# Embedding weights in eight pieces, attention weights behind the first image, probabilities' transfers first, and the search's value in PSUM

### What is the reference?

```python
tn = (t - mu) * rsqrt(var + EPS) * ln_gamma + ln_beta        # t: 196 patches x 3840 terms
h = concat([cls_tok, einsum('bnp,pd->bnd', tn, W) + b])        # 197 tokens x 192
...
q, k, v = (layernorm(h) @ W_qkv + b_qkv)                       # rotary on q and k, 12 heads of 16
h = h + softmax(q k / sqrt(16)) v @ W_out + b_out
...
probs = softmax(layernorm(h) @ switch_w + switch_b); prob_max = max(probs); routes = argmax(probs)
sort_idx = lexsort((-prob_max, routes))                        # rank of a token in its expert
keep = rank < capacity                                         # capacity = int(1.25 * N / 8)
y = where(keep, gelu(xf @ w1[e] + b1[e]) @ w2[e] + b2[e], xf)
out = h + y * prob_max
```

### What does the change do?

The embedding weights come in eight pieces, each of two transfers: 97 partitions with all five shifts and 24 partitions with the first shift alone. Each piece is folded by five instructions on VectorE as it lands. The first image's pixels are loaded ahead of the last two pieces, and the rounding goes to ScalarE. The attention weights are prepared after the first step of the pipeline; the cosine tables are loaded apart from the other constants. Turning the probabilities and writing `pflat` come ahead of the barrier, reading `eb` ahead of the experts' weights. The empty records are written by the sync queue with plain transfers. The tables of rows and experts are computed ahead of the search, which takes 29 steps, is written out without a loop, keeps `took` in PSUM and computes `below` with a scalar operand.

```diff
--- before.py
+++ after.py
-STEPS = 30
+STEPS = 29
...
-        def run_images(eng, step):
+        def run_images(eng, step, prepare=None):
 
 
 
 
             for s in range(-1, 7):
                 step(s, s % 2, s // 2)
+                if s < 0 and prepare is not None:
+                    prepare()
...
-            sp.dma_start(wr[:, :, :, :], wraw).then_inc(S["w_in"], 16)
             sp.dma_start(gb[:, 0, :, :], graw).then_inc(S["g_in"], 16)
-            sp.dma_start(gb[:, 1, :, :], braw).then_inc(S["b_in"], 16)
-            sp.dma_start(cst[:, :], consts).then_inc(S["c_in"], 16)
+            sp.dma_start(gb[:, 1, :, :], braw).then_inc(S["g_in"], 16)
+            sp.dma_start(cst[:, C_MULT:N_CONST], consts[:, C_MULT:N_CONST]).then_inc(S["c_in"], 16)
+            sp.dma_start(cst[:, 0:C_COS], consts[:, 0:C_COS]).then_inc(S["c_in"], 16)
+
+            def embedding(k):
+                sp.dma_start(wr[0:FULL, k, :, :], wraw[0:FULL, k, :, :]).then_inc(S[f"w_in{k}"], 16)
+                sp.dma_start(wr[FULL:KP, k, 0:1, :], wraw[FULL:KP, k, 0:1, :]).then_inc(S[f"w_in{k}"], 16)
+            for k in range(KT - 2):
+                embedding(k)
+            sp.dma_start(xb[:, 0, :, 0:PATCHES], xt[0:1, :, :, :].rearrange("g p k t -> (g p) k t")).then_inc(S["x_in0"], 16)
+            for k in range(KT - 2, KT):
+                embedding(k)
             sp.dma_start(brow0[:, :], tokb.partition_broadcast(P)).then_inc(S["tb_in"], 16)
...
+            sp.dma_start(cst[:, C_COS:C_MULT], consts[:, C_COS:C_MULT]).then_inc(S["cs_in"], 16)
             def image_in(s, p, half):
                 (a, b, m, c, d), (on_a, on_b, on_m, on_c, on_d) = images_of(s)
-                if embeds(s):
+                if embeds(s) and not starts(s):
...
+            def embedding_high():
+
+                for k in range(2):
+                    at = slice(KT // 2 * k, KT // 2 * (k + 1))
+                    act.wait_ge(S["prep"], PREP[f"centre{k}"])
+                    act.activation(wfs[:, 0, at, :], wf[:, at, :], ACT.Copy, scale=SCALE).then_inc(S["wfs_hi"], 1)
+
+            def weights_high():
+
+                act.wait_ge(S["prep"], PREP["wcent"])
+                act.wait_ge(S["ws_in"], 16 * 13)
+                act.activation(wst[:, 0, :], wstage[:, 0, :], ACT.Copy).then_inc(S["wst_hi"], 1)
+                act.activation(wst[:, 2, :], wstage[:, 1, :], ACT.Copy).then_inc(S["wst_hi"], 1)
+                act.activation(wst[64:P, 3, :], wstage[64:P, 2, :], ACT.Copy).then_inc(S["wst_hi"], 1)
...
+                if starts(s):
+                    act.wait_ge(S["x_in0"], 16)
+                    act.activation(xs[:, 0, :, 0:PATCHES], xb[:, 0, :, 0:PATCHES], ACT.Copy).then_inc(S["xs_hi"], 1)
+                    act.activation(xsq[:, :, 0:PATCHES], xb[:, 0, :, 0:PATCHES], ACT.Square).then_inc(S["sq"], 1)
+                    embedding_high()
+                    return
...
+            def bias(k):
+                pe.wait_ge(S[f"w_in{k}"], 32)
+                for n in range(SHIFTS):
+                    rows = KP if n == 0 else FULL
+                    last = pe.matmul(ps[:, 4, 0:D], gb[0:rows, 1, k, n:n + 1].broadcast_to([rows, P]), wr[0:rows, k, n, :],
+                                     start=(k == 0 and n == 0), stop=(k == KT - 1 and n == SHIFTS - 1))
+                return last
+
+            def folded(k):
+                pe.wait_ge(S["prep"], PREP[f"fold{k}"])
+                return pe.matmul(ps[:, 7, 0:D], ones[0:KP, :], wf[:, k, 0:D], start=(k == 0), stop=(k == KT - 1))
+            for k in range(KT - 1):
+                bias(k)
+                if k > 0:
+                    folded(k - 1)
+            folded(KT - 2)
+            folded(KT - 1).then_inc(S["prep_ps"], 1)
+            bias(KT - 1).then_inc(S["prep_ps"], 1)
...
+            def weights():
+
+                pe.wait_ge(S["ws_in"], 16 * 13)
+                for k in range(2):
+                    o, at = ps[:, k, 0:NW // 2], slice(NW // 2 * k, NW // 2 * (k + 1))
+                    pe.matmul(o, ones[:, :], wstage[:, 0, at], start=True, stop=False)
+                    pe.matmul(o, ones[0:64, :], wstage[0:64, 1, at], start=False, stop=True).then_inc(S["prep_ps"], 1)
...
-            dve.wait_ge(S["g_in"], 16)
+            dve.memset(wstage[:, 2, :], 0.0).then_inc(S["prep"], 1)
+            dve.memset(ones[:, :], 1.0).then_inc(S["prep"], 1)
+            dve.memset(near[:, :, :, :], 0.0).then_inc(S["prep"], 1)
+            dve.memset(std1[:, :, :], 0.0).then_inc(S["prep"], 1)
+            dve.wait_ge(S["c_in"], 32)
+            dve.tensor_copy(idh[:, :], ident).then_inc(S["prep"], 1)
+            dve.tensor_copy(trih[:, :], cst[:, C_TRI:C_TRI + P]).then_inc(S["prep"], 1)
+            dve.tensor_copy(code[:, 0, :], cst[:, C_VALID:C_VALID + 2]).then_inc(S["prep"], 1)
+            dve.tensor_copy(wf[:, :, D], cst[0:KP, C_MULT:C_MULT + 1].broadcast_to([KP, KT])).then_inc(S["prep"], 1)
+            dve.wait_ge(S["g_in"], 32)
             for k in range(KT):
...
+                dve.wait_ge(S[f"w_in{k}"], 32)
+                dve.tensor_scalar(wf[:, k, 0:D], wr[:, k, 0, :], gb[:, 0, k, 0:1], None, ALU.mult).then_inc(S["prep"], 1)
+                for n in range(1, SHIFTS):
+                    dve.wait_ge(S["prep"], PREP[f"fold{k}"] - SHIFTS + n)
+                    dve.scalar_tensor_tensor(out=wf[0:FULL, k, 0:D], in0=wr[0:FULL, k, n, :], scalar=gb[0:FULL, 0, k, n:n + 1], in1=wf[0:FULL, k, 0:D],
+                                             op0=ALU.mult, op1=ALU.add).then_inc(S["prep"], 1)
+            dve.wait_ge(S["xs_hi"], 1)
+            dve.tensor_tensor(xs[:, 1, 0:KT // 2, 0:PATCHES], xb[:, 0, 0:KT // 2, 0:PATCHES], xs[:, 0, 0:KT // 2, 0:PATCHES], ALU.subtract).then_inc(S["xs_lo0"], 1)
+            dve.wait_ge(S["prep_ps"], PREP_PS["gs"])
...
+            for k in range(2):
+                at = slice(KT // 2 * k, KT // 2 * (k + 1))
+                dve.scalar_tensor_tensor(out=wf[:, at, 0:D], in0=ps[0:KP, 7, 0:D].unsqueeze(1).broadcast_to([KP, KT // 2, D]),
+                                         scalar=cst[0:KP, C_CENTRE:C_CENTRE + 1], in1=wf[:, at, 0:D], op0=ALU.mult, op1=ALU.add).then_inc(S["prep"], 1)
+            for k in range(2):
+                at = slice(KT // 2 * k, KT // 2 * (k + 1))
+                dve.wait_ge(S["wfs_hi"], k + 1)
+                dve.wait_ge(S["prep"], PREP[f"centre{k}"])
+                dve.scalar_tensor_tensor(out=wfs[:, 1, at, :], in0=wf[:, at, :], scalar=SCALE, in1=wfs[:, 0, at, :],
+                                         op0=ALU.mult, op1=ALU.subtract).then_inc(S["prep"], 1)
...
+            def weights():
+
+                for n in range(2):
+                    at = slice(NW // 2 * n, NW // 2 * (n + 1))
+                    dve.wait_ge(S["prep_ps"], PREP_PS["wsum"] - 1 + n)
+                    for k in range(2):
+                        dve.scalar_tensor_tensor(out=wstage[:, k, at], in0=ps[:, n, 0:NW // 2], scalar=-1.0 / D, in1=wstage[:, k, at], op0=ALU.mult,
+                                                 op1=ALU.add).then_inc(S["prep"], 1)
...
+            sp.wait_ge(S["prow"], 6)
+            sp.dma_start(pflat.rearrange("a i n -> i a n"), prow[:, :, :]).then_inc(S["pf_out"], 16)
             early_done(sp)
             sp.dma_start(c3[:, :], consts3).then_inc(S["c3_in"], 16)
+            sp.wait_ge(S["pf_out"], 16)
+            for e in range(EXPERTS):
+                sp.dma_start(eb[16 * e:16 * e + 16, :, :], pflat.rearrange("a i n -> a (i n)").rearrange("a (c n) -> c a n", c=16)).then_inc(S["eb_in"], 16)
...
             sp.wait_ge(S["padrec"], 1)
             for t in range(2):
                 sp.dma_start(records[DUMMY + t * P:DUMMY + (t + 1) * P, :], padrec[:, :]).then_inc(S["pad_out"], 16)
             for q in range(2):
                 sp.wait_ge(S[f"sc_done{q}"], 16 * IMAGES)
+            sp.wait_ge(S["plan"], PLAN["tails"])
+            for e in range(EXPERTS):
+                end = sp.value_load(tails[0:1, e:e + 1], min_val=0, max_val=DUMMY - PT)
+                for t in range(2):
+                    sp.dma_start(records[bass.ds(end + t * P, P), :], padrec[:, :]).then_inc(S["tail_out"], 16)
+            for e in range(2, EXPERTS):
+                weights(e)
             sp.wait_ge(S["tail_out"], 32 * EXPERTS)
             sp.wait_ge(S["pad_out"], 32)
-            sp.wait_ge(S["plan"], PLAN["tables"])
+            sp.wait_ge(S["plan"], PLAN["cut_cnt"])
...
-            for e in range(EXPERTS):
-                for t in range(2):
-                    pool.indirect_dma_start(records, bass.IndirectOffsetOnAxis(ap=tails[:, t, e:e + 1], axis=0), padrec[:, :],
-                                            None, bounds_check=DUMMY - 1, oob_is_err=False).then_inc(S["tail_out"], 16)
-            pool.wait_ge(S["tail_out"], 32 * EXPERTS)
...
-            pe.drain().then_inc(S["early"], 1)
-            early_done(pe)
             pe.wait_ge(S["pall"], 2 * IMAGES)
+            pe.wait_ge(S["route"], 12 * IMAGES)
```

(179 more changed lines are left out.)

36 lines of the change are left out of this document (8 added, 28 removed).

### Where does the old version spend its time?

How to read it: one execution, slowest core, us unless ns; L and a number is a source line. 1 busy time by engine, 2 the same in 40 slices (tenths; PEclk the granted TensorE clock), 3 DMA queues, 4 the chain that set the end, 5 groups by cost and what they waited for, 6 DMA issues and landing times. The chain is left out here.

```text
span 1957.5 us, 64821 instructions
## 1 busy us (share of the span) xinstructions
PE 1651.1 (84%) x19502; PEld 1277.4 (65%) x19503; DVE 1490.8 (76%) x4064; ACT 1274.8 (65%) x2404; POOL 1369.7 (70%) x2435
## 2 busy tenths in 40 slices
PE   3469999999999999999999999997311499999998
PEld 3346767676767676766676666665211398999997
DVE  4568888888888888888888888887259666666664
ACT  0137777777777777777777777775223377777775
POOL 4246777778777878777777777773467377777775
PEclk9679999999999999999999999998555699999999
DMA  6022232323232222222222222210134111111110
GB/s 144 19 46 62 53 75 52 72 52 72 55 69 56 68 57 67 57 67 58 66 59 65 60 64 61 63 47 14 56 100 143 34 59 55 55 54 50 54 55 22
DMA packets 129935, 119.33 MB, mean 61 GB/s; under 512 B 11311, under 2 KB 123734, under 8 KB 129754
## 3 DMA queue, kind: packets, MB, share of 16 engines
q1 hardware_dynamic: 117490, 97.36, 21.2%
q0 software_dynamic: 12384, 21.21, 3.0%
HBM read 87.40 MB, written 35.59 MB: 63 GB/s over the span
## 5 line engine op out<-in xcount | busy, mean ns | idle before, releaser
L970 DVE TENSOR_REDUCE mx<-ps 128x4 f32<-128x788 f32 x384 | 374.5, 975 | 32.6 <-PE ps L755 19.2
L499 ACT ACTIVATE pt<-ps 128x788 f32<-128x788 f32 x384 | 318.2, 829 | 86.8 <-PE ps L675 86.6
L647 PE MATMUL ps<-wfs,xs 121*128 121x193 f16 x3072 | 308.5, 251 | 9.9 <-DVE xs L926 7.9
L647 PEld LDWEIGHTS ps<-wfs,xs 121*128 121x128 f16 x3072 | 254.3, 99 | 41.8 <-issue 40.7
L1513 DVE TENSOR_TENSOR hl<-hf,hh 128x512 f16<-128x512 f32 x171 | 119.2, 697 | 147.0 <-ACT hh L1310 146.2
L1388 PE MATMUL ps<-xt,w1s 128*128 128x256 f16 x1710 | 197.4, 274 | 2.3 <-issue 2.1
L623 PE MATMUL ps<-wst,t 128*128 128x384 f16 (+1 forms) x1280 | 193.8, 290 | 3.4 <-DVE rb L977 3.4
L1281 POOL DMA_INDIRECT out_dram<-orow,xr x114 | 150.0, 1316 | 64.9 <-issue 51.6
L690 PE MATMUL ps<-pt,va 128*32 128x197 f32 (+1 forms) x3072 | 170.2, 339 | 19.5 <-ACT pt L499 19.4
L675 PE MATMUL ps<-q2t,kms 64*128 64x197 f16 x1536 | 133.4, 250 | 56.4 <-ACT pt L499 54.0
L1404 PE MATMUL ps<-w2s,hh 128*128 x1368 | 180.4, 246 | 0.0
(11 more groups left out here) (247 smaller groups left out, 4156.4 us busy)
## 6 DMA issues: line engine op xcount, KB each, us to landing
xb<-in_xt_dram SPq DMA_DIRECT2D x64, 741.1 KB
xr<-records SPq DMA_DIRECT2D x57, 196.0 KB, 2.5
hp<-hx SPq DMA_DIRECT2D x64, 96.0 KB
hr<-hp SPq DMA_DIRECT2D x64, 96.0 KB
f<-in_L_ffn_w_dram SPq DMA_DIRECT2D x8, 576.0 KB
wr<-in_wr_dram SPq DMA_DIRECT2D x1, 3630.0 KB
hp<-hx SPq DMA_DIRECT2D x64, 51.0 KB
hr<-hp SPq DMA_DIRECT2D x64, 51.0 KB
```

Source lines behind the costliest of these rows:

```text
L499: act.activation(pt[:, :, 2 * u:2 * u + 2, :].rearrange("p k c n -> p c k n"), ps[:, 2:4, 0:2 * TOK].rearrange("p c (k n) -> p c k n", k=2 ...
L647: last = pe.matmul(ps[:, 6, t * 256:t * 256 + D + 1], xs[:, a, k, t * P:(t + 1) * P], wfs[:, w, k, :], start=(k == 0 and j == 0), stop=(k ...
L970: dve.tensor_reduce(mx[:, :, 2 * u:2 * u + 2].rearrange("p q i -> p i q"), ps[:, 0:2, 0:2 * TOK].rearrange("p i (q n) -> p i q n", q=2), A ...
```

### How long did it take before?

| | |
|---|---|
| median of three runs | 1959.14 us |
| profiled execution, its own time | 1959.41 us |
| span of its profile | 1957.5 us |
| TensorE matmuls busy | 1651.1 us (84%) |
| VectorE busy | 1490.8 us (76%) |
| ScalarE busy | 1274.8 us (65%) |
| GpSimd busy | 1369.7 us (70%) |
| TensorE busy from 0 to 40 us and from 40 to 76 us | 10.27 and 16.48 us |
| TensorE busy from 1405 to 1430, 1430 to 1467, 1467 to 1524 us | 1.06, 8.62, 9.35 us |
| VectorE busy in the same three stretches | 1.70, 27.34, 51.98 us |

### What happened to the run time?

Slower: a run takes 1.2% more time than it did.

The kernel became slower: 1981.26 us median of four runs (1979.81 to 1982.30), against 1959.12 us before; ratio 1.0116, interval 1.0099 to 1.0134. The forecast was 1882 us.

The account below looks back on a forecast made before the run. Three stages set the end: preparation before the first image, the 64-image loop (nothing counted), and the search before the experts' tiles. Gains of 35 + 16 + 20 + 2 - 2 + 6 = 77 us gave 1882 us, range 1866 to 1900.

Parts of the forecast that it names:

- Loading: Start, embedding weights: last piece lands at 27 us, against 29.4 for the whole weight before, with 16% of the bytes left out.
- Preparing behind the first image, and folding by pieces: Start: each eighth folded while the next arrives, attention preparation after the first image; first matmul at 34 to 36, net 35 us.
- Probabilities' transfers first: Before the search: turning and first transfer ahead of the barrier, eight behind it; search starts at about 1415, 16 us gained.
- Preparing the search: Ahead of the search: the row table, moved there, costs 2 us.
- The search's value in PSUM: Search steps: candidate's update no longer stretched while GpSimd subtracts, 29 x 0.7 = 20 us, plus 2.3 us for the step left out.
- The end of the search: After the search's steps: its shorter end and earlier record loads return 6 us; experts' weights should be ready in time.
- The way to end slower: 64-image loop: worse order with the new entry, 1.3 us per image, 83 us, about 1965 us; chance of slower 0.02.

### Why was the prediction wrong?

The main cause, outright: the change loads each eighth of the embedding weights with a transfer over 97 partitions, and that transfer ran on one DMA engine. The trace shows its packets of 3,840 bytes one behind the other, 0.149 us each, at 27 GB/s and 0.07 of the sixteen engines, where the single transfer of 121 partitions before had mostly 11 packets in flight and that stretch moved 160 GB/s. That it was one engine is read from the one packet in flight and the share; the trace doesn't name engines. A piece took 14.4 us or more, the first embedding matmul began at 132.0 us instead of 76.1, and the kernel took 1981.26 us instead of 1959.12. With 96 partitions and 1 partition in transfers of their own, the same bytes in the same rows, it took 1886.34 us; the kernel before, with its one transfer cut at partition 97 and nothing else changed, took 2049.85 us.

The Trainium skill, page "DMA: Bandwidth & Descriptors", section "Why a DMA increments its semaphore by 16 and not by 1", gives the rule: a transfer takes "the largest k ≤ 16 that divides both of those dim sizes", the slowest dimensions of its two sides. By it 97, a prime, goes to 1 engine, 121 to 11 and 96 to 16. The runs agree: one packet in flight with 97 partitions, most often 11 with 121, and most often 16 with 96 and 1.

Point by point:

- *Loading, the step that failed.* The prediction put the last piece at 27 us, where the whole weights had landed at 29.4. The only ground it gives is the 16% of bytes left out, so it took the rate of the transfer over 121 partitions for the pieces too. The last piece landed at 125.8 us. Nothing in the profile before showed a transfer over 97 partitions; its rate had to come from the shape, and the prediction never asked how many engines the new shape would use. That is 96 of the 99 us between forecast and result: the start was to end 35 us earlier, and by the second image's embedding matmuls it ended 60.8 us later. (The weights are 3.72 MB, 121 rows of 30,720 bytes; the prediction's 3.63 comes from 3,630 units of 1,024 bytes.)
- *Preparing behind the first image, and folding by pieces.* Right, once the pieces are spread: with 96 and 1 partitions the second image's embedding matmuls began at 60.9 us instead of 93.5, a gain of 32.6 us where 35 had been forecast. With the weights in one transfer of 121 partitions and the rest of the change they began at 78.2 us, so about half of the gain, 15.3 us, needs no pieces; that kernel took 1905.21 us, and 1889.10 us with the same bytes in eight pieces, so dividing is worth 16.1 us.
- *Probabilities' transfers first.* Right: from the last routing instruction to the search's first, 30.2 us became 14.3, 16 us as forecast.
- *Preparing the search.* Right: computing the row table ahead of the search was to cost 2 us, and from the search's first instruction (`pe_e`) to its first step 4.7 us became 6.7.
- *The search's value in PSUM.* Right in the mechanism, too small in size. The forecast was 20 us from updates that GpSimd no longer stretches and 2.3 us for the step left out; 30 steps in 92.9 us became 29 in 63.2, a gain of 29.7. Before, 14 of the candidate's 30 updates took 1.33 to 2.12 us instead of 0.22, in sum 20.5 us too long; after, all 29 took 218 or 219 ns although GpSimd was busy for 50.5 of the 67 us from 1498 to 1565 us. What the prediction left out is the addition for `below`: before, 14 of 30 took 0.49 to 1.40 us instead of 0.16, in part while VectorE had to wait for TensorE's sum anyway. The 30 steps were 24.8 us longer than 30 undisturbed ones of 2.27 us, so this and the rest made some 4.3 us beside the 20.5. And a step now takes 2.18 us, 2.6 us less for 29 steps. The prediction's average of 2.97 us divides 86.0 us by 29 steps; only 27 lie between its two rows, 3.19 us each. No run separates the value in PSUM from the scalar operand of `below`.
- *The end of the search.* Wrong: 6 us of gain were forecast, and 2.6 us were lost. From the count after the last step to the first expert's matmul 19.5 us (1529.23 to 1548.70) became 22.0 (1548.46 to 1570.48). The prediction took the experts' weights to be ready in time. They had been before: GpSimd had been idle for 19.4 us when the first records came. After, the search ends while GpSimd still subtracts, and its last subtraction ends at 1563.6 us, behind the tables (1558.9) and 4 us after the first records had come (1559.5); the first tile's small instructions on GpSimd follow it. Beside the subtractions the scan over 788 columns takes 3.12 us instead of 1.80:

```profile
1530.85 1.80 DVE L1473 TENSOR_TENSOR_SCAN tied<-one,tie 128x788 f32<-128x788 f32 x1
...
1541.67 0.18 POOL L1260 COPY small<-tct 128x2 f32<-128x2 f32 x1 [19.37 <-DMA xr<-records]
```

```profile
1550.86 3.12 DVE L1537 TENSOR_TENSOR_SCAN tied<-one,tie 128x788 f32<-128x788 f32 x1
...
1558.65 0.28 DVE L1555 COPY tct<-ps 128x114 f32<-128x114 f32 x1 [0.87 <-PE ps L1390]
```

The sync queue now issues the 16 writes of empty records, for 12.3 us, before it loads the third expert's weights. What these writes cost was not measured by a run without them, but the chain of waits of the kernel after runs through them:

```profile
1493.28 0.33 SPq L1243
...
1499.88 6.40 DMA f<-in_L_ffn_w_dram
...
1510.00 1.65 POOL w1s L1283
...
1561.24 2.35 POOL w2s L1289
...
1569.46 1.01 PE ps L1430 x8
1570.48 2.33 PE ps L1438 x10
```

- *The way to end slower.* The prediction saw it in the loop, 1.3 us for an image. From the second image's embedding to the last routing instruction the loop took 1310.0 us instead of 1308.0, so that wasn't it.

Taken together: the start turned 35 us of gain into 61 us of loss by one odd number. The middle, from the last routing instruction to the first expert's matmul, gained 41.1 us (16.0 + 29.7 - 2.0 - 2.6) where 42 were forecast. That the two agree is luck in part: the search gave 7.7 us more than the 22 in the sum (20 + 2) and its end 8.6 us less than the 6 there. The same luck brought the kernel with spread pieces, at 1886.34 us, within 5 us of the forecast of 1882.

### What carries over to other kernels?

Look at the number of partitions of every transfer that is cut or reshaped, not only at its bytes: here 97 partitions, a prime number, cost 95 us against 96 and 1 in transfers of their own, and full pieces of 121 partitions, with 19% more bytes, only some 3 us more than those. A rate read from one transfer need not hold for another shape: with the same rows of 30,720 bytes, 121 partitions had 11 packets in flight and 97 had one. When new transfers are on the path that sets the end, work out their engines before their bytes. When one stage loses, read the others by themselves: 41 us of gain in the middle were hidden behind this loss. And count the steps between two rows before dividing by them: here 27 steps were taken for 29.

### What did the runs show of the hardware that was not expected?

- A transfer that keeps one packet in flight moves 26 to 27 GB/s, with small rows and with large ones: packets of 3,840 bytes took 0.149 us, and packets of 30,720 bytes, with the transfer of before cut at partition 97, took 1.14 us.
- More packets in flight are not as many times faster. With 11 in flight a packet of 30,720 bytes took 2.35 us, twice as long as alone, so together they moved about 144 GB/s (11 x 30,720 bytes in 2.35 us), some five times the rate of one.
- With the pieces spread (96 + 1 partitions), VectorE sets the pace of the start: its fold instructions of one input, 0.32 us otherwise, take up to 2.67 us while GpSimd clears buffers. In the search, instructions of the same kind on single columns weren't stretched beside GpSimd's subtractions (0.15 to 0.21 us), while behind it the one over 788 columns that forms `tie` took 1.41 us beside them and 0.63 us in the kernel before without them. What tells these apart was not tried.
